# Second batch prepared two attention steps up, LayerNorm scale and offset applied to the transposed tile, filling and drain in new written-out orders

## The chip, the cores and the metric

The kernel runs on one core of one Trainium2 chip. The metric is device time in microseconds (us) of one execution. The five engines of the core are named as the profile names them: PE is TensorE (PEld its weight loads), DVE VectorE, ACT ScalarE, POOL GpSimd; SP is SyncE, which here only issues transfers. They run side by side, each through its own list of instructions in order, and wait for each other by semaphores.

## The reference

The input x is 2 batches x 1024 tokens x 128 channels. All arithmetic is float32.

```
# part 1: LayerNorm without scale, then attention over all 1024 tokens of a batch, one head of width 128
h = norm(x); q, k, v = h@Wq.T+bq, h@Wk.T+bk, h@Wv.T+bv       # q, k then turned by a rope table
x = x + softmax(q k^T / 8) v
# part 2: x = x + f(norm(x)), f = two layers of
h = shift_token(x)                     # upper half of the channels taken from the token before
q, k, v = split(h @ wqkv)              # 8 heads of 64
q, k = l2norm(q)*qs, l2norm(k)*ksc     # then rotary tables with decay
x = x + local_attention(q, k, v) @ wo  # windows of 64 tokens, each sees itself and the one before
h = norm(shift_token(x)) * ln_g + ln_b
a, g = split(h @ w1 + b1)
x = x + (a * gelu(g)) @ w2 + b2
```

## The kernel before, in words

The 2048 tokens are 16 tiles of 128 tokens, 8 per batch. Part 1 works on 4 groups of 4 tiles (groups 0 and 1 are the first batch, 2 and 3 the second). Part 2 works on a number g from 0 to 31: tile g%16, layer g//16.

Every engine's list is written out by hand, in five stretches. (1) The start loads, normalises and transposes the groups of the first batch, and makes keys, queries and values of them. (2) The attention (`attend`) has steps j = 0 to 9: PE does at step j the scores of tile j-1 (`run_S`: six products of 128x512, from operands split in a rounded and a rest part, L320 to L322), the transposes of the probabilities of tile j-2 (`run_T`, L1832) and the product with the values of tile j-3 (`run_AV`, L1839). In between come the pieces of the second batch: `transposes` (L1791), `projection` (L1797) and `values_out` (L1803) on PE, `normalise` (L1144) and `keys`, `queries`, `values_in` on DVE, the copies `transposed` (L751) and the rounding `high` (L756) on ACT, the rests `low` (L503) on POOL. (3) The filling is a list of single pieces, `run_X(g)`, that ends the attention (tiles 7 to 15) while it starts part 2. (4) `stream` repeats one fixed order for 20 steps, one tile of part 2 a step. (5) The drain is again a list of single pieces.

ACT also rounds the weights in stretch 2 (`wqkv_h`, L793, at steps 2 and 3; `w1_h`, L796, at step 4), and POOL takes their rests (L524, L528). A tile x1 of part 1 is finished on DVE (`run_x1`); four of them are aggregated, POOL takes the inverse root (`second_rstd`: L518, L338) and scales a tile (`run_xs`, L534). SP then moves the tile, shifted by one token, into `h_r` (`run_Dh`, three transfers), and PE transposes it (`run_hT`, L1952). That is how part 2 begins.

LayerNorm scale and offset of part 2 go into the weights before: POOL multiplies w1 by ln_g (`w1g`, L622), and PE multiplies w1 by ln_b in 12 products of one column (L1869), which DVE adds to b1 (L1246). The normalised tile `hn` is transposed by PE (`run_hnT`, L1940); ACT copies it rounded to `hnTh` (L811), DVE takes the rest `hnTl` (L1416), and PE multiplies both with w1 (`up0` to `up2`).

PSUM has 8 banks; which bank a piece uses stands in `BANK`, and for single pieces of the lists in `PLACED`. Before a piece of PE, the list has the waits for the bank's last reader.

Of the kernel before, what the change touches and what calls it, by code (L numbers as in the profile page):

```python
# [27 lines left out]
P = 128  # L28
# [36 lines left out]
    AV={7: 6, 8: 4, 9: 7, 10: 7, 11: 7, 12: 5, 13: 4, 14: 5, 15: 1},  # L65
    S={0: 0, 1: 2, 2: 0, 3: 2, 4: 0, 5: 2, 6: 0, 7: 2, 8: 0, 9: 2, 10: 2, 11: 0, 12: 6, 13: 4, 14: 6, 15: 6},
    T={8: 0, 9: 2, 10: 6, 11: 0, 12: 4, 13: 4, 14: 0, 15: 2},
    hT={0: 4, 1: 1, 2: 6, 3: 4, 4: 1, 5: 0, 6: 0, 7: 7, 8: 4, 9: 3, 31: 5},
    hnT={0: 7, 1: 1, 2: 1, 3: 4, 24: 0, 25: 7, 26: 4, 27: 5, 28: 6, 29: 2, 30: 4, 31: 0},
    k={0: 5, 1: 4, 2: 5, 3: 3, 4: 1, 5: 3, 6: 5, 9: 4, 30: 7, 31: 1},  # L70
    kT={0: 5, 1: 2, 2: 5, 3: 6, 4: 3, 5: 2, 6: 4, 7: 3, 28: 4, 29: 3, 30: 0, 31: 1},
    oT={1: 6, 2: 2, 3: 2, 4: 3, 5: 6, 6: 7, 27: 0, 28: 2, 29: 7, 31: 0},
    pT0={0: 3, 1: 3, 2: 0, 3: 3, 4: 5, 5: 0, 6: 7, 7: 2, 30: 6, 31: 6},
    pT1={0: 5, 1: 5, 2: 1, 3: 1, 4: 3, 5: 5, 27: 7, 28: 6, 29: 7, 30: 1, 31: 5},
    pv0={0: 5, 1: 0, 2: 0, 3: 3, 4: 2, 5: 6, 6: 2, 27: 3, 28: 2, 30: 6, 31: 6},
    pv1={0: 2, 1: 4, 2: 5, 3: 2, 4: 7, 5: 2, 6: 1, 27: 0, 28: 6, 29: 4, 30: 7, 31: 4},
# [67 lines left out]
def build(nc, d, out):  # L144
    ctx = ExitStack()
    with ctx:
# [28 lines left out]
        b1 = sb("b1", [HK, DEPTH, 2, HC])  # L175
        w2 = sb("w2", [HK, DEPTH, HC, P])
# [43 lines left out]
        lng, lnb = (mid[:, MID - 16 + n * DEPTH:MID - 16 + (n + 1) * DEPTH] for n in range(2))  # L220
# [3 lines left out]
        w1g = spot(5468, [P, DEPTH, 2, HE])  # L224
# [33 lines left out]
        s_eye, s_pack, s_mid, s_w1, s_xpos, s_wqkv, s_w2 = (sem("s_" + n) for n in "eye pack mid w1 xpos wqkv w2".split())  # L258
# [7 lines left out]
        s_wg = sem("s_wg")  # L266
        s_bpe = sem("s_bpe")
# [36 lines left out]
        d_ag, d_hn, d_hnTl, d_u0, d_u1, d_u2, d_xo = (sem(f"d_{n}") for n in "ag hn hnTl u0 u1 u2 xo".split())  # L304
# [72 lines left out]
        def _(sp):  # L377
# [104 lines left out]
            run_Dout(23)
            run_Dout(24)
# [10 lines left out]
        def _(gp):  # L494
# [2150 lines left out]
```

## Time and profile before

| | us |
|---|---|
| median of 3 runs (lowest, highest) | 413.46 (411.38, 413.87) |
| the profiled execution | 413.62 |
| its span, first to last instruction | 411.8 |
| PE busy in the span | 397.8 |
| DVE, ACT, POOL busy | 331.2, 323.0, 301.4 |

The profiled execution is one run; its span is 1.8 us shorter than its time, which holds the start and the end of the launch. Times in the rows are us from the start of the span. A matmul's end is modelled, and the next one starts before it.

### The profile page before, as it was taken

What the parts mean: (1) busy time and instruction counts of PE and PEld (TensorE: products, weight loads), DVE (VectorE), ACT (ScalarE), POOL (GpSimd) and SP (SyncE); (2) the same over time, 40 slices, a digit from 0 to 9 for tenths busy, and PEclk for the clock granted to TensorE, in tenths of its full rate; (3) what the DMA queues carried; (4) which work ended last, traced back from release to release, by engine and by line L of the source; (5) the groups of instructions that cost most, each with busy time, mean ns of one, the idle gap of its engine ahead of it and who ended that gap; (6) DMA issues with size and microseconds to landing.
All of it is one profiled execution on the core that took longest, in us unless ns stands there. A gap on an engine that the chain in (4) does not pass through costs nothing.

```text
span 411.8 us, 12213 instructions
## 1 busy us (share of the span) xinstructions
PE 397.8 (97%) x4489; PEld 353.3 (86%) x4489; DVE 331.2 (80%) x862; ACT 323.0 (78%) x693; POOL 301.4 (73%) x334
## 2 busy tenths in 40 slices
PE   3999979999999999999999999999999999999997
PEld 3688878888998988999989898989898999989887
DVE  5685656998788877988888889888989888887765
ACT  2287544587687679989898998989898989898953
POOL 2249875978396876997877878788888888889331
PEclk9999998999999999999999999999999999999999
DMA  8800001001312011111111211211222122211111
GB/s 264 356 8 0 2 10 38 9 8 42 68 38 64 20 30 40 40 43 39 42 40 40 45 41 43 44 42 41 53 45 51 40 47 47 48 42 45 40 29 40
DMA packets 29843, 20.86 MB, mean 51 GB/s; under 512 B 20326, under 2 KB 24550, under 8 KB 29528
## 3 DMA queue, kind: packets, MB, share of 16 engines
q1 hardware_dynamic: 29496, 19.69, 19.0%
q8 instruction: 36, 0.59, 0.6%
q10 hardware_dynamic: 288, 0.39, 0.3%
q14 instruction: 23, 0.19, 0.2%
HBM read 6.43 MB, written 1.05 MB: 18 GB/s over the span
## 4 chain that ended last, share of the span: by engine, by line
PE 89%; ACT 3%; DMA 3%; DVE 2%; SPq 1%; issue 1%; POOL 1%; ACTq 0%; POOLq 0%; DVEq 0%
PE ps L320 10%; PE ps L322 9%; PE ps L321 9%; PE ps L1905 8%; PE ps L1929 7%; PE ps L1894 7%; PE ps L1979 6%; PE ps L1839 5%; PE ps L1987 3%; PE ps L2007 3%; PE ps L2025 3%; PE ps L1921 3%; PE ps L1946 3%; PE ps L1832 3%; PE ps L1888 3%; PE ps L1797 2%
## 5 line engine op out<-in xcount | busy, mean ns | idle before, releaser
L802 ACT ACTIVATE arena<-ps,arena,yy 128x128 f32<-128x128 f32 x256 | 93.5, 469 | 14.7 <-DVE arena L1270 14.4
L338 POOL TENSOR_TENSOR yy<-mm,minus_half 128x17 f32<-128x17 f32 (+2 forms) x36 | 100.1, 2781 | 3.0
L1265 DVE TENSOR_REDUCE arena<-ps 128x4 f32<-128x512 f32 x64 | 43.2, 678 | 12.7 <-PE ps L1894 12.4
L1252 DVE TENSOR_TENSOR arena<-ps,xtab 128x512 f32<-128x512 f32 x64 | 43.8, 684 | 7.2 <-PE ps L322 6.2
L557 POOL TENSOR_TENSOR arena<-arena 128x512 f32<-128x512 f32 x32 | 41.0, 1282 | 6.6 <-DVE arena L1255 6.3
L562 POOL TENSOR_TENSOR arena<-arena 128x512 f32<-128x512 f32 x32 | 40.9, 1278 | 5.2 <-DVE arena L1255 5.1
L1255 DVE TENSOR_TENSOR arena<-ps,xtab 128x512 f32<-128x512 f32 x64 | 43.5, 680 | 0.0
L320 PE MATMUL ps<-wqkv_h,qh 128*128 128x512 f32 x96 | 43.1, 449 | 0.0
L1404 DVE TENSOR_REDUCE mm<-arena 128x16 f32<-128x1024 f32 x32 | 38.7, 1209 | 0.4 <-ACT arena L886 0.2
L1905 PEld LDWEIGHTS ps<-arena 128*64 128x64 f32 x1024 | 32.6, 137 | 6.5 <-issue 5.7
L322 PE MATMUL ps<-wqkv_h,ql 128*128 128x512 f32 x96 | 38.0, 396 | 0.0
L321 PE MATMUL ps<-wqkv_l,qh 128*128 128x512 f32 x96 | 37.8, 393 | 0.0
L1905 PE MATMUL ps<-arena 128*64 128x65 f32 x1024 | 37.3, 225 | 0.4 <-DMA arena<-arena 0.4
L540 POOL TENSOR_TENSOR arena<-arena,yy 128x512 f32<-128x512 f32 x32 | 33.5, 1046 | 3.1 <-POOL yy L338 2.9
L1929 PE MATMUL ps<-wo,arena 128*128 128x128 f32 x256 | 34.3, 277 | 0.9 <-ACT arena L858 0.9
L1894 PE MATMUL ps<-arena 64*64 64x128 f32 x1024 | 33.4, 269 | 0.0
L1929 PEld LDWEIGHTS ps<-wo,arena 128*128 128x128 f32 x256 | 31.1, 191 | 1.6 <-issue 0.9
L1894 PEld LDWEIGHTS ps<-arena 64*64 64x64 f32 x1024 | 30.1, 133 | 2.3
L1839 PEld LDWEIGHTS ps<-arena 128*128 128x128 f32 x256 | 30.1, 192 | 1.4 <-issue 1.1
L1839 PE MATMUL ps<-arena 128*128 128x128 f32 x256 | 31.3, 275 | 0.0
L320 PE MATMUL ps<-kTh,w_h 128*114 128x256 f32 x96 | 29.3, 306 | 0.1
L1276 DVE SCALAR_TENSOR_TENSOR arena<-ps,b,arena 114x256 f32<-114x256 f32 (+1 forms) x48 | 21.7, 476 | 9.6 <-ACT arena L872 8.4
(142 smaller groups left out, 1098.3 us busy)
## 6 DMA issues: line engine op xcount, KB each, us to landing
arena<-arena SPq DMA_DIRECT2D x64, 130.0 KB, 2.3
arena<-in_wqkv SPq DMA_DIRECT2D x1, 1536.0 KB, 12.8
arena<-in_xpos SPq DMA_DIRECT2D x1, 1024.0 KB, 9.8
arena<-xs SPq DMA_DIRECT2D x32, 32.0 KB
out<-x_in SPq DMA_DIRECT2D x16, 64.0 KB, 1.6
arena<-xs SPq DMA_DIRECT2D x32, 31.8 KB
arena<-x2s SPq DMA_DIRECT2D x30, 32.0 KB
arena<-x2s SPq DMA_DIRECT2D x30, 31.8 KB
```

The source lines that it names most:

```text
L320: eng.matmul(o, hi, wh, start=start, stop=False)
L321: eng.matmul(o, hi, wl, start=False, stop=False)
L322: return eng.matmul(o, lo, wh, start=False, stop=stop)
L338: gp.tensor_tensor(y, x, minus_half[:, 0:x.shape[1]], ALU.pow).then_inc(done, 1)
L802: last = act.activation(pr[:, s % 2, b, c, :], ps[:, bank("sc", g)[b], c * P:(c + 1) * P], ACT.Exp, bias=nb[:, s, b * HP + c:b * HP + c + ...
L1252: dve.tensor_tensor(qk[:, r, a, :].rearrange("p (h c) -> p h c", h=H), ps[:, b, :].rearrange("p (h c) -> p h c", h=H), xtab[:, 2 * a, row: ...
L1255: return dve.tensor_tensor(halves(t2[:, a, :]), halves(ps[:, b, :])[:, :, ::-1, :], xtab[:, 2 * a + 1, row:row + 1, :].rearrange("p o (b c ...
L1265: return dve.tensor_reduce(out=mx[:, s, b * HP:(b + 1) * HP], in_=ps[:, bank("sc", g)[b], :].rearrange("p (c n) -> p c n", c=HP), axis=AX. ...
L1839: last = pe.matmul(ps[:, bank("AV", g), 0:P], paT[:, g % 2, c * P:(c + 1) * P], va[:, g // TB * TB + c, :], start=(c == 0), stop=(c == TB ...
L1894: last = pe.matmul(ps[W * w:W * (w + 1), bank("sc", g)[b], c * P:(c + 1) * P], qT[rows, s % 2, c, W * w:W * (w + 1)], kT[rows, c, s * P + ...
L1905: last = pe.matmul(ps[W * w:W * (w + 1), bank, c * (DH + 1):(c + 1) * (DH + 1)], prT[:, b, c, W * w:W * (w + 1)], v[:, s, h, :], start=Tru ...
L1929: last = pe.matmul(ps[:, bank("wo", g), 0:P], oT[:, s % 2, c, :], wo[:, g // T, c, :], start=c == 0, stop=c == HP - 1)
```

## The change

1. The second batch is prepared earlier. `normalise(2)` stands before the attention, `normalise(3)` at its step 1; transposes and keys of groups 2 and 3 move from steps 4 and 5 to 2 and 3, the queries from 6 and 7 to 4 and 5, the values from 8 and 9 to 6 and 7. `transposes` waits tile by tile. The projection of the queries of group 1 moves behind the first scores.
2. ln_g and ln_b no longer go into the weights: `w1g`, the 12 products and the add to b1 are gone. POOL copies `ln_gb` and b1. ACT writes `hnTh` as an Identity activation with scale and bias per partition, DVE first writes the scaled tile `hn_f` (tensor_scalar from PSUM), then subtracts `hnTh` from it.
3. wqkv is loaded in two halves, the first before the rotary table. One slot of `v_own` is set to zero, and ACT waits at tile 3 for a transfer of it.
4. `PLACED` and the lists of filling and drain are new on all engines; the steps of `stream` are the same, but for which waits of the filling its first step repeats.

```diff
 PLACED = dict(
-    AV={7: 6, 8: 4, 9: 7, 10: 7, 11: 7, 12: 5, 13: 4, 14: 5, 15: 1},
+    AV={7: 7, 8: 0, 9: 7, 10: 0, 11: 4, 12: 0, 13: 5, 14: 7, 15: 3},
...
+            sp.dma_start(wqkv[:, 0, :], d["wqkv"][:, 0, :]).then_inc(s_wqkv[0], 16)
             sp.dma_start(xpos[:, :, :, :], d["xpos"]).then_inc(s_xpos, 16)
-            sp.dma_start(wqkv[:, :, :], d["wqkv"]).then_inc(s_wqkv, 16)
+            sp.dma_start(wqkv[:, 1, :], d["wqkv"][:, 1, :]).then_inc(s_wqkv[1], 16)
...
             low(1, kTl[:, group(0)], kT32[:, 0, :], kTh[:, group(0)], s_kh, s_kl[0])
-            gp.wait_ge(s_kl[1], 1)
-            low(2, ql[:, group(1)], qT32[:, 1, :], qh[:, group(1)], s_qh, s_ql[1])
             gp.wait_ge(s_mid, 16)
-            gp.wait_ge(s_w1, 16)
-            for l in range(DEPTH):
-                gp.tensor_scalar(w1g[:, l], w1[:, l], lng[:, l:l + 1], 1.0, ALU.mult, ALU.mult).then_inc(s_wg, 1)
+            gp.tensor_copy(ln_gb[:, :], ln_in).then_inc(s_gb, 1)
+            gp.tensor_copy(b1[:].rearrange("p l a c -> p (l a c)"), b1_in).then_inc(s_b1, 1)
...
                 for n in range(3):
                     weights_low(l, n)
+                if l == 0:
+                    gp.wait_ge(s_kl[1], 1)
+                    low(2, ql[:, group(1)], qT32[:, 1, :], qh[:, group(1)], s_qh, s_ql[1])
...
             second_rstd(0)
-            low(4, ql[:, group(3)], qT32[:, 1, :], qh[:, group(3)], s_qh, s_ql[3])
             run_xs(0)
             run_xs(1)
+            low(4, ql[:, group(3)], qT32[:, 1, :], qh[:, group(3)], s_qh, s_ql[3])
+            run_xs(2)
             table(0, 1)
-            run_xs(2)
+            second_rstd(1)
             table(1, 1)
...
             def astep(j):
-                if j in (4, 5):
-                    transposed(j - 2, 7)
+                if j in (2, 3):
+                    transposed(j, 7)
...
+                if j in (3, 4):
+                    high(j - 1, kT32, kTh, s_ak, s_kh)
                 if j in (5, 6):
-                    high(j - 3, kT32, kTh, s_ak, s_kh)
-                if j in (7, 8):
-                    high(j - 5, qT32, qh, s_aq, s_qh)
+                    high(j - 3, qT32, qh, s_aq, s_qh)
...
-                act.activation(hnTh[:, s, :], ps[:, bank("hnT", g), 0:P], ACT.Copy).then_inc(a_hnTh, 1)
+                act.activation(hnTh[:, s, :], ps[:, bank("hnT", g), 0:P], ACT.Identity,
+                               bias=ln_gb[:, DEPTH + l:DEPTH + l + 1], scale=ln_gb[:, l:l + 1]).then_inc(a_hnTh, 1)
...
-                dve.tensor_tensor(hnTl[:, s, :], ps[:, bank("hnT", g), 0:P], hnTh[:, s, :].bitcast(F32), ALU.subtract).then_inc(d_hnTl, 1)
+                dve.tensor_scalar(hn_f[:, :], ps[:, bank("hnT", g), 0:P], ln_gb[:, l:l + 1], ln_gb[:, DEPTH + l:DEPTH + l + 1],
+                                  ALU.mult, ALU.add).then_inc(d_hnf, 1)
+                need(dve, d_hnf, g + 1)
+                dve.tensor_tensor(hnTl[:, s, :], hn_f[:, :], hnTh[:, s, :].bitcast(F32), ALU.subtract).then_inc(d_hnTl, 1)
...
             def astep(j):
+                if j == 1:
+                    need(pe, s_aq, 1)
+                    projection(1, 0, 6, s_apq)
+                if j in (2, 3):
+                    need(pe, s_av, 1)
+                    need(pe, s_ak, j)
+                    transposes(j, 7)
                 if j in (4, 5):
-                    need(pe, s_b1, 1)
-                    need(pe, s_ak, j - 2)
-                    transposes(j - 2, 7)
+                    need(pe, s_ak, 4)
+                    need(pe, s_aq, j - 2)
+                    projection(j - 2, 0, 7, s_apq)
...
-                if j == 2:
...
-                                last = pe.matmul(ps[0:HK, 7, n:n + 1], w1[:, l, a, c * HK:(c + 1) * HK], lnb[:, l:l + 1],
-                                                 start=True, stop=True)
...
-                if j in (4, 5):
-                    projection(j - 2, 1, 7, s_apk)
+                if j in (2, 3):
+                    projection(j, 1, 7, s_apk)
```

PE in the attention, from the second half of the scores of tile 1 on; first before, then changed (L1869 are the products for the bias, L1832 and L1837 the transposes of tile 0's probabilities, L1798 the transposes of group 2, L1804 its projection):

```order
L320 MATMUL ps<-kTh,qh 128x512
L321 MATMUL ps<-kTl,qh 128x512
L322 MATMUL ps<-kTh,ql 128x512
L1869 MATMUL ps<-arena 114x1 x12
L1832 MATMUL ps<-eye_z,arena 128x128 x8
```

```order
L321 MATMUL ps<-kTh,qh 128x512
L322 MATMUL ps<-kTl,qh 128x512
L323 MATMUL ps<-kTh,ql 128x512
L1798 MATMUL ps<-eye_z,arena 128x128 x4
L1837 MATMUL ps<-eye_z,arena 128x128 x8
L1804 MATMUL ps<-arena 128x512
```

The products for the bias are gone, and transposes and key projection of group 2 stand around the first transposes of probabilities.

ACT at the same place, from the first exponentials on; first before, then changed (L774 and L776 are the exponentials of a tile, L768 and L770 the copy of its transposed probabilities, L756 and L758 the rounding of keys or queries, L793 and L795 that of wqkv, L751 and L753 the copy of a transposed group):

```order
L774 ACTIVATE arena,den<-ps,nbias 128x1024
L768 ACTIVATE arena<-ps 128x1024
L774 ACTIVATE arena,den<-ps,nbias 128x1024
L756 ACTIVATE qh<-arena 128x512
L793 ACTIVATE wqkv_h<-arena 128x1536
L768 ACTIVATE arena<-ps 128x1024
```

```order
L776 ACTIVATE arena,den<-ps,nbias 128x1024
L753 ACTIVATE arena<-ps 128x512
L770 ACTIVATE arena<-ps 128x1024
L776 ACTIVATE arena,den<-ps,nbias 128x1024
L758 ACTIVATE qh<-arena 128x512
L795 ACTIVATE wqkv_h<-arena 128x1536
L753 ACTIVATE arena<-ps 128x512
L770 ACTIVATE arena<-ps 128x1024
```

The copies of groups 2 and 3 (L753) now stand here, that of group 3 behind the rounding of wqkv.

POOL at the end of the attention; first before, then changed (L503 and L505 are the rests of queries, of group 2 and then of group 3; L518, L338 and L520, L339 the inverse root for tiles 0 to 3; L534 and L536 the scaled tiles xs):

```order
L503 TENSOR_TENSOR ql<-arena,qh 128x512
L518 TENSOR_SCALAR nm<-mv 128x4
L338 TENSOR_TENSOR rstd<-var,minus_half 128x4
L503 TENSOR_TENSOR ql<-arena,qh 128x512
L534 TENSOR_SCALAR xs<-x_in,nm,rstd 128x128 x2
```

```order
L505 TENSOR_TENSOR ql<-arena,qh 128x512
L520 TENSOR_SCALAR nm<-mv 128x4
L339 TENSOR_TENSOR rstd<-var,minus_half 128x4
L536 TENSOR_SCALAR xs<-x_in,nm,rstd 128x128 x2
L505 TENSOR_TENSOR ql<-arena,qh 128x512
```

The first two scaled tiles now stand ahead of the last rest of queries.

## Rows read from the trace of the kernel before

**Rows 1.** Page, busy us of each engine, its share of the span, instructions.
```profile
PE 397.8 (97%) x4489; PEld 353.3 (86%) x4489; DVE 331.2 (80%) x862; ACT 323.0 (78%) x693; POOL 301.4 (73%) x334
```

**Rows 2.** Busy us by stretch: PE, PEld, DVE, ACT, POOL, granted clock, DMA, GB/s.
```profile
61.99:63.00 1.01, 1.01 (x3) 0.90 (x4) 0.22 (x2) 0.28 (x1) 1.01 (x2) 0.50 0.09 19
...
215.00:300.00 85.00, 85.00 (x1086) 76.39 (x1085) 74.16 (x191) 76.91 (x175) 69.29 (x75) 1.00 0.20 44
...
395.00:411.80 16.80, 13.98 (x125) 12.96 (x124) 9.86 (x33) 5.64 (x14) 2.77 (x7) 1.00 0.09 25
```

**Rows 3.** Waits of PE: who for whom, us in total, times, longest.
```profile
PE ps L1952 <- DMA arena<-xs: 2.3, 1, 2.3
...
PE ps L1832 <- ACT arena L774: 0.9, 1, 0.9
PE ps L1929 <- ACT arena L858: 0.9, 2, 0.7
```

**Rows 4.** PE in order of time: start, us, line, [idle before, releaser].
```profile
17.34 0.59 PE L320 MATMUL ps<-kTh,qh 128*128 128x512 f32 x1
...
20.31 2.46 PE L1869 MATMUL ps<-arena 128*114 128x1 f32 x24
22.64 1.07 PE L1832 MATMUL ps<-eye_z,arena 128*128 128x128 f32 x8
...
26.01 1.06 PE L1832 MATMUL ps<-eye_z,arena 128*128 128x128 f32 x8 [0.91 <-ACT arena L774]
...
57.76 1.95 PE L1839 MATMUL ps<-arena 128*128 128x128 f32 x16
61.99 0.44 PE L1952 MATMUL ps<-eye_z,arena 128*128 128x128 f32 x1 [2.28 <-DMA arena<-xs]
62.09 0.77 PE L320 MATMUL ps<-kTh,qh 128*128 128x512 f32 x1
...
64.79 0.58 PE L320 MATMUL ps<-wqkv_h,qh 128*128 128x512 f32 x1
```

**Rows 5.** POOL in order of time, end of the attention.
```profile
50.80 1.27 POOL L503 TENSOR_TENSOR ql<-arena,qh 128x512 fp32r<-128x512 f32 x1 [0.98 <-ACT qh L756]
...
52.21 1.04 POOL L338 TENSOR_TENSOR rstd<-var,minus_half 128x4 f32<-128x4 f32 x1
55.81 1.28 POOL L503 TENSOR_TENSOR ql<-arena,qh 128x512 fp32r<-128x512 f32 x1 [2.57 <-ACT qh L756]
57.07 0.87 POOL L534 TENSOR_SCALAR xs<-x_in,nm,rstd 128x128 f32<-128x128 f32 x2
```

**Rows 6.** ACT in order of time, first steps of the attention.
```profile
24.67 1.11 ACT L774 ACTIVATE arena<-ps,nbias 128x1024 f32<-128x1024 f32 x1
...
26.27 1.49 ACT L793 ACTIVATE wqkv_h<-arena 128x1536 fp32r<-128x1536 f32 x1
...
31.02 0.61 ACT L751 ACTIVATE arena<-ps 128x512 f32<-128x512 f32 x1
```

**Rows 7.** DVE in order of time, the normalised tiles.
```profile
7.33 2.37 DVE L1144 TENSOR_SCALAR arena<-x_in,mv,rstd 128x128 f32<-128x128 f32 x8
...
26.47 3.22 DVE L1144 TENSOR_SCALAR arena<-x_in,mv,rstd 128x128 f32<-128x128 f32 x4
```

**Rows 8.** Groups of ACT instructions by shape: count | busy us, mean ns | idle before.
```profile
L802 ACT ACTIVATE arena<-ps,arena,yy 128x128 f32<-128x128 f32 x256 | 93.5, 469 | 14.7 <-DVE arena L1270 14.4
...
L811 ACT ACTIVATE kTh<-ps 128x128 fp32r<-128x128 f32 x32 | 9.1, 286 | 0.8 <-PE ps L1940 0.8
```

**Rows 9.** DVE, then POOL, in order of time in one step of the stream.
```profile
207.57 0.28 DVE L1416 TENSOR_TENSOR kTh<-ps,kTh 128x128 fp32r<-128x128 f32 x1
208.46 0.69 DVE L1265 TENSOR_REDUCE arena<-ps 128x4 f32<-128x512 f32 x1 [0.61 <-PE ps L1894]
...
207.70 3.08 POOL L338 TENSOR_TENSOR yy<-mm,minus_half 128x17 f32<-128x17 f32 x1
```

**Rows 10.** One line's instructions: ns shortest/median/longest, first and last start.
```profile
L1270 DVE SCALAR_TENSOR_TENSOR arena<-arena,yy x64: 131/152/965, 80.8 to 389.8; 128x4 f32<-128x4 f32 x64
```

More of the change, by code:

```diff
@@ L219, in build @@
         scales = mid[:, 4 * W:4 * W + 2 * DEPTH * DH].rearrange("p (a l c) -> p a l c", a=2, l=DEPTH)
-        lng, lnb = (mid[:, MID - 16 + n * DEPTH:MID - 16 + (n + 1) * DEPTH] for n in range(2))
+        ln_in = mid[:, MID - 16:MID - 16 + 2 * DEPTH]
         b1_in = mid[0:HK, MID - 12:MID]
@@ L257, in build @@
         s_x = [sem(f"s_x{n}") for n in range(3)]
-        s_eye, s_pack, s_mid, s_w1, s_xpos, s_wqkv, s_w2 = (sem("s_" + n) for n in "eye pack mid w1 xpos wqkv w2".split())
+        s_eye, s_pack, s_mid, s_w1, s_xpos, s_w2 = (sem("s_" + n) for n in "eye pack mid w1 xpos w2".split())
+        s_wqkv = [sem(f"s_wqkv{l}") for l in range(DEPTH)]
         s_rope = [sem(f"s_rope{n}") for n in range(2)]
@@ L1569, in _ @@
+            run_rc0(0)
+            run_nb0(1)
+            run_on0(0)
+            run_on1(0)
+            run_mx1(1)
+            run_hTl(4)
+            run_nb1(1)
+            run_qTc(2)
+            run_pq(3)
+            run_mv(9)
+            run_pk(3)
             run_mx(13)
             run_x1(11)
-            run_mv(9)
-            run_x2(1)
-            run_mv(10)
+            run_n2(3)
+            run_rc1(1)
+            run_on1(1)
+            run_mx1(2)
+            run_nb1(2)
+            run_mx0(2)
@@ L1574, in _ @@
+            run_rc0(1)
+            run_nb0(2)
+            run_pq(4)
+            run_x2(0)
+            run_on0(1)
+            run_pk(4)
+            run_qTc(3)
+            run_mv(10)
+            run_mx(14)
+            run_n2(4)
+            run_x1(12)
+            run_qTc(4)
+            run_mv(11)
+            run_x2(1)
+            run_mx(15)
+            run_bn(0)
+            run_hTl(5)
+            run_rc0(2)
+            run_rc1(2)
             run_ag(0)
-            run_mv(11)
+            run_on1(2)
@@ L1760, in _ @@
             run_hn_last(30)
-            run_u1(28)
+            run_u1(26)
             run_hn_last(31)
@@ new lines, in _ @@
+            pe.wait_ge(s_ax1, 9)
+            run_v(0)
+            pe.wait_ge(a_sqq, 1)
+            run_k(1)
+            run_v(1)
+            pe.wait_ge(a_sqk, 1)
+            run_AV(9)
+            pe.wait_ge(a_vc, 2)
+            run_qT(0)
+            pe.wait_ge(a_sqq, 2)
+            run_T(10)
+            pe.wait_ge(s_aex, 12)
+            run_S(12)
+            pe.wait_ge(s_ax1, 10)
+            run_hT(3)
+            pe.wait_ge(a_sqk, 2)
+            run_kT(0)
+            pe.wait_ge(s_apTa, 11)
@@ new lines, in _ @@
+            pe.wait_ge(d_on1, 2)
+            run_q(4)
+            run_wo(0)
+            pe.wait_ge(s_apTa, 13)
+            run_S(14)
+            pe.wait_ge(a_oTc, 1)
+            run_k(4)
+            pe.wait_ge(a_sqq, 5)
+            run_qT(3)
+            pe.wait_ge(d_on0, 2)
+            run_pT1(2)
+            pe.wait_ge(a_ex1, 3)
+            pe.wait_ge(d_x2, 1)
+            run_T(13)
+            pe.wait_ge(a_ex0, 3)
+            run_oT(1)
+            pe.wait_ge(a_pTc1, 3)
+            run_qT(4)
@@ new lines, in _ @@
+            pe.wait_ge(a_sqk, 5)
+            run_AV(12)
+            pe.wait_ge(s_apTa, 14)
+            run_wo(1)
+            run_pT0(2)
+            pe.wait_ge(a_oTc, 2)
+            run_hT(5)
+            pe.wait_ge(s_aex, 15)
+            run_S(15)
+            pe.wait_ge(a_pTc0, 3)
+            run_kT(3)
+            pe.wait_ge(d_qTc, 4)
+            run_pv1(2)
+            pe.wait_ge(d_x2, 2)
+            run_pv0(2)
+            pe.wait_ge(s_ax1, 13)
+            pe.wait_ge(a_kTc, 4)
+            run_sc(3)
@@ new lines, in _ @@
+            pe.wait_ge(a_sqq, 6)
+            run_wo(2)
+            pe.wait_ge(s_apTa, 15)
+            run_pT1(3)
+            run_pT0(3)
+            pe.wait_ge(d_qTc, 6)
+            run_hT(6)
+            pe.wait_ge(a_kTc, 5)
+            pe.wait_ge(s_ax1, 14)
+            run_sc(4)
+            pe.wait_ge(a_pTc0, 4)
+            run_pv1(3)
+            pe.wait_ge(d_x2, 3)
+            run_pv0(3)
+            pe.wait_ge(a_pTc1, 4)
+            run_hT(7)
+            pe.wait_ge(a_vc, 6)
+            run_k(6)
```

1233 lines of the change are left out of this document (557 added, 676 removed).

## The prediction, as it was put on record before the changed kernel ran

> **What bounds the kernel.** I read the page's busy times first: PE is busy in 397.8 of 411.8 us [rows 1]. Next the busy time by stretch: in the stream PE fills 85.00 of 85.00 us, while DVE has 74.16 and ACT 76.91 [rows 2]. So the 20 steps of the stream can only become slower, and what can be gained lies where PE waits or works on what is dropped. Third the list of PE's waits: 2.3 us for the first shifted tile of part 2, 0.9 for the exponentials of tile 1, 0.9 in two pieces for a copy of ACT ahead of wo [rows 3]. Last the timelines around these places, to see who made PE wait. The longest wait is a chain: POOL takes the inverse root at 52.21, then stands 2.57 us until ACT has rounded the last queries, does their rest at 55.81, and only at 57.07 begins to scale the first tiles [rows 5]. PE ends its last product with the values 1.95 us after 57.76 and gets the tile at 61.99 [rows 4]. After that wait the granted clock is 0.50, the lower of its two levels (1.2 GHz) [rows 2].
>
> The sum is made against the profiled execution: 413.62 us, span 411.8, the 1.8 between them taken as unchanged. The median of the runs, 413.46, is 0.16 lower.
>
> **The change, part by part.**
>
> *Start.* PE waits now for each normalised tile instead of four. Eight of them take 2.37 us [rows 7], 0.30 each, so the transposes can start three tiles, 0.9 us, sooner. What follows up to the first scores at 17.34 [rows 4] is a chain over DVE and ACT, which moves up with them. But the projection of the queries of group 1, which filled PE's wait for that chain, now stands behind the first scores and is done afterwards; it gives nearly all of it back. Between -0.8 and +0.1 I take -0.1.
>
> *Bias products.* The line L1869 has PE from 20.31 to 22.64 [rows 4]: -2.3, on PE's path. On POOL two small copies take the place of the products of w1 with ln_g; on DVE the add to b1 falls away. Neither is waited for there: 0.
>
> *Wait of 0.91 at 26.01* [rows 4]. Tile 1's exponentials start at 24.67 [rows 6], behind the copy of tile 0's transposed probabilities, which the bias products had pushed back. Those transposes now come near 20.8 (20.31 and the four transposes of group 2) instead of 22.64. The wait goes: -0.9.
>
> *New order of the second batch.* Transposes, projections and products of groups 2 and 3 are moved, not removed: 0 by themselves. What is late next is the copy of group 3. On ACT it stands behind the exponentials of tile 1, one rounding and the rounding of wqkv. In the trace these three run without a pause from 24.67 to 27.76 (26.27 and 1.49), 3.1 us, and a copy of a group takes 0.6 [rows 6]. PE needs the copy for the key projection of group 3 once it has the exponentials (1.11) and has made tile 1's transposes (1.06 [rows 4]). It waits 3.1 + 0.6 - 1.1 - 1.1: +1.5. Queued behind it on PE are the product with the values of tile 0 and everything after. I add 0.2 for the transposes of group 3, which now wait for DVE's keys of group 2 (0 if DVE is ahead). Bounds for both: 0, if ACT runs ahead, and 3, if the copy also waits for the second rounding of wqkv (1.49).
>
> DVE normalises group 3 in 3.22 us while POOL works, eight tiles in 2.37 when it doesn't [rows 7]; the change moves that to a stretch where POOL waits. DVE is not PE's limit there: 0.
>
> So the attention ends 2.3 + 0.9 + 0.1 - 1.7 = 1.6 us earlier: PE would reach the end of the product begun at 57.76 at about 58.1 instead of 59.7.
>
> *Wait for the first tile.* POOL's list up to the inverse root at 52.21 has one rest of queries more (like the 1.27 at 50.80) and a memset; it loses the two products for w1, and the 0.98 that it waited at 50.80 for ACT, whose rounding of those queries now comes two steps sooner [rows 5]. So the root comes between 50.5 and 53.5. It takes 1.04, and the tiles are scaled right behind it, since the rest of group 3's queries now stands later: at 51.5 to 54.6 instead of 57.07. From scaling to PE's transpose the trace has 61.99 - 57.07 = 4.9 us [rows 4, 5]. The tile is there at 56.4 to 59.5, while PE, which first does one more product with the values (1.95), comes to it near 60. The 2.28 us go: -2.3. Behind that rest now stands the third scaled tile; the queries it serves are first read by the scores of tile 12, many pieces later.
>
> *Clock.* The six products of a tile's scores take 64.79 - 62.09 = 2.70 us at 0.50; the twelve from 17.34 to 20.31 take 2.97, 1.49 for six [rows 4]. Without the wait I count the full clock: -1.2.
>
> *Filling.* The same pieces in another order. Of the two waits at wo, 0.9 [rows 3], the longer one, 0.7, is at the end of the filling, where a table load of ACT for gelu runs ahead of the copy; in the new list more products of PE stand between. -0.7. Bounds: -0.9 and, for new waits, +3 (some five late hand-overs, half to all of the 0.9 seen).
>
> *Scale and offset on the transposed tile.* No row has an Identity with two operands per partition. Its neighbours on ACT: a 128x128 copy takes 286 ns, a 128x128 exponential with scale and bias per partition 469 [rows 8]. I take the second: +0.18 us a tile. On DVE one more 128x128 instruction from PSUM, like the subtraction's 0.28 [rows 9], and a wait on itself: +0.35 a tile. Who waits: in the stream DVE stands 0.61 us behind the subtraction until the scores are there [rows 9], so 0.53 fits in this step; a step is 9.8 us long (two instructions a tile, 64 from 80.8 to 389.8 [rows 10]), so ACT's 85.00 - 76.91 = 8.1 us of idle time are 0.9 a tile. PE: 0. In the drain the last tiles have less cover; against that the transfer of the last tile's values, which PE waited for, is issued earlier. I take 0 for the drain. Bounds: -1, and +1.5: PE has 13.98 of the last 16.80 us [rows 2], so up to three tiles can lie bare.
>
> Sum: -1.6 - 2.3 - 1.2 - 0.7 = -5.8, to **407.8 us**.
>
> **Rivals.**
>
> *The new orders give back.* Filling and drain are new on five engines; if about five hand-overs come late by half to all of the 0.9 seen, 2 to 4.5 us are lost: 409.8 to 412.3. For it: the trace has just such waits [rows 3]. Against: before, only two of them were left in a list of this kind. Chance 0.20.
>
> *The clock falls at the new wait.* 0.91 us did not bring it down, 2.28 did [rows 4]; 1.5 lies between. It would cost about what it cost after 61.99: 407.8 + 1.2 = 409.0. Chance 0.10.
>
> *The wait only moves.* If the scaled tiles are late all the same (POOL held behind a rounding of ACT), 2.3 + 1.2 stay: 411.3. Chance 0.04.
>
> *Slower: the subtraction meets POOL.* It read PSUM and one tile in SBUF; now it reads two in SBUF. A DVE instruction of that kind is in the trace, 128x4, with 152 ns in the median and 965 at the longest [rows 10]: some are held 0.8 us. If the subtraction is held so at each step of the stream, DVE is 0.35 + 0.8 = 1.15 late, against 0.61 of cover: 0.54 x 20 = 10.8 us, 418.6. It decides from holds of about 0.55 us on the mean: the 5.8 gained are 0.29 a step, which with the 0.61 of cover less the 0.35 makes 0.55. Against: right behind the subtraction's place POOL runs the inverse root, 3.08 us from 207.70 [rows 9], started by the DVE reduction just ahead of it, and by the median in [rows 10] most of those instructions are not held. Chance 0.07.
>
> The same mechanism in full, each hold as long as POOL's instruction: the subtraction, coming at about 208.2, would wait for the root's end at 210.78, 2.6 us less the 0.26 of cover that is left, 20 times, 47 us: 455. The median of 152 ns speaks against it; chance 0.01. That is a rule of the Trainium skill (SBUF — State Buffer, SBUF: two separate sides): an instruction of VectorE with two inputs in SBUF and one of GpSimd that reads SBUF lock each other out for a whole instruction. The trace agrees with it only in part, with 965 ns at the longest.
>
> **The numbers.** Forecast 0.58, at 407.8 with its own range 405.4 to 409.3: below, the new waits of 1.7 don't appear and the drain gives 0.7; above, half of the drain's bound and a late hand-over. Rivals 0.20, 0.10, 0.04, and 0.07 with 0.01. The range 405.4 to 411.5 takes in the clock's case, that of the moved wait and most of the orders', and leaves out about 0.2. About 1% is what a measurement can tell: faster means below 409.3. Faster: 0.58 and 0.07 of the clock's case and 0.02 of the orders': 0.67. Same: 0.25. Slower: 0.08, the last rival in its two sizes.
>
> **What would show it.** Right: no wait of PE for the transfer of `xs`, granted clock 1.00 from the first scores to the end, the first transpose of part 2 near 60; a wait of about 1.5 us of PE for ACT's copy of a group near 26; PE without idle time in the stream; the Identity near 0.47, the subtraction near 0.28. Wrong: a 0.50 stretch after 26, several new waits of PE between 60 and 150, DVE instructions of the subtraction's line near 1 us.

## The result

The changed kernel takes 409.61 us in the median of 7 runs (409.48 to 410.77), the kernel before 413.46 (411.32 to 414.05, 7 runs). The ratio is 0.9933, with a 95% interval of 0.9905 to 0.9961: a gain of 0.67%, where 1.37% was forecast. The ratio goes by the means of the runs (409.99 and 412.74); the medians lie 0.93% apart, since the runs of the kernel before fall into two groups (411.3 to 412.3 and 413.1 to 414.2 us) and its median moves with how many fall into which. 409.61 lies in the range of 405.4 to 411.5, but by the means only half of the gain came, by the medians two thirds. It came nearest to the rival in which the new orders give back (409.8 to 412.3).

The profiled execution of the changed kernel took 410.69 us, span 408.8. The page's busy line answers to [rows 1]; PE has 2.8 us less of work, DVE 10.8 more:

```profile
PE 395.0 (97%) x4465; PEld 349.9 (86%) x4465; DVE 342.0 (84%) x893; ACT 327.8 (80%) x693; POOL 302.1 (74%) x335
```

Next the busy time by stretch, as in [rows 2]. The first stretch begins with the first tile of part 2 and takes in the scores behind it; the second lies in the stream, the third is the drain. The clock stays at 1.00, the full one, and PE still has no idle time in the stream:

```profile
60.25:62.53 2.28, 2.28 (x18) 2.05 (x17) 1.00 (x4) 1.38 (x3) 0.00 (x0) 1.00 0.02 5
212.00:297.00 85.00, 85.00 (x1087) 76.49 (x1086) 77.15 (x202) 78.23 (x176) 69.72 (x75) 1.00 0.20 44
392.00:408.80 16.80, 13.74 (x115) 12.53 (x110) 11.52 (x39) 6.75 (x15) 3.97 (x10) 1.00 0.09 25
```

The list of PE's waits answers to [rows 3] (L1943 are the transposes pT1, L1804 a projection, L1918 kT, L1902 values of part 2). The wait for xs is gone; new ones stand there, and behind the start the longest is for a DVE instruction:

```profile
...
PE ps L1943 <- DVE arena L1276: 1.4, 1, 1.4
PE ps L1804 <- ACT arena L753: 1.2, 1, 1.2
PE ps L321 <- issue: 1.0, 1, 1.0
PE ps L1918 <- POOL arena L542: 0.5, 1, 0.5
...
PE ps L1902 <- ACT arena L839: 0.4, 1, 0.4
...
PE ps L321 <- ACT arena L804: 0.2, 1, 0.2
PE ps L1837 <- ACT arena L776: 0.2, 1, 0.2
```

PE in order of time, to be read against [rows 4]: first scores, first transposes of probabilities, the wait for group 3's copy, the end of the attention, the first tile of part 2 (L1949), and the wait at the end of the filling.

```profile
17.50 0.47 PE L321 MATMUL ps<-kTh,qh 128*128 128x512 f32 x1 [1.04 <-issue]
...
22.02 1.07 PE L1837 MATMUL ps<-eye_z,arena 128*128 128x128 f32 x8 [0.22 <-ACT arena L776]
...
27.91 1.13 PE L1804 MATMUL ps<-arena 128*128 128x512 f32 x2 [1.22 <-ACT arena L753]
...
56.68 3.73 PE L1844 MATMUL ps<-arena 128*128 128x128 f32 x32
60.25 0.27 PE L1949 MATMUL ps<-eye_z,arena 128*128 128x128 f32 x1
...
165.46 0.66 PE L1943 MATMUL ps<-eye_z,arena 128*128 128x128 f32 x4 [1.37 <-DVE arena L1276]
```

Up to 60.25 all looks as forecast: the product that began at 57.76 begins at 56.68, two of them run on (x32), and the tile is there. The gain is lost behind that: the second product with w2 of the stream begins at 176.97 us, before at 179.48, only 2.5 us earlier. The changed kernel, then the kernel before:

```profile
176.97 0.94 PE L1976 MATMUL ps<-w,arena 114*128 114x128 f32 x6
```

```profile
179.48 0.94 PE L1979 MATMUL ps<-w,arena 114*128 114x128 f32 x6
```

This product serves as a mark below. From the first scores to it the trace before has 162.1 us, the changed kernel 159.5.

POOL at the end of the attention answers to [rows 5], ACT's rounding and the copy behind it to [rows 6]. The tiles xs are scaled 4.6 us earlier than before; the copy of group 3 (L753) waits for the end of the rounding (L795):

```profile
51.28 1.03 POOL L339 TENSOR_TENSOR rstd<-var,minus_half 128x4 f32<-128x4 f32 x1
52.48 0.88 POOL L536 TENSOR_SCALAR xs<-x_in,nm,rstd 128x128 f32<-128x128 f32 x2 [0.17 <-POOL rstd L339]
53.33 1.27 POOL L505 TENSOR_TENSOR ql<-arena,qh 128x512 fp32r<-128x512 f32 x1
```

```profile
25.90 1.48 ACT L795 ACTIVATE wqkv_h<-arena 128x1536 fp32r<-128x1536 f32 x1
27.27 0.58 ACT L753 ACTIVATE arena<-ps 128x512 f32<-128x512 f32 x1
```

### The profile page after: what moved, and what is told of

It reads as the page before. It is cut to its first block, busy times and chain, and to the rows that moved or that the text cites. A ratio compares the mean times of both kernels' runs of the same rounds, so it can differ in the third digit from the quotient of the medians.

```text
span 408.8 us, 12226 instructions
## 1 busy us (share of the span) xinstructions
PE 395.0 (97%) x4465; PEld 349.9 (86%) x4465; DVE 342.0 (84%) x893; ACT 327.8 (80%) x693; POOL 302.1 (74%) x335
## 3 DMA queue, kind: packets, MB, share of 16 engines
HBM read 6.43 MB, written 1.05 MB: 18 GB/s over the span
## 4 chain that ended last, share of the span: by engine, by line
PE 62%; ACT 2%; issue 1%; DVE 0%; POOL 0%; ACTq 0%
PE ps L1902 7%; PE ps L321 7%; PE ps L323 7%; PE ps L322 7%; PE ps L1976 6%; PE ps L1926 6%; PE ps L1891 5%; PE ps L1943 3%; PE ps L1918 3%; PE ps L2004 3%; PE ps L2022 3%; PE ps L1984 3%; PE ps L1885 2%; PE ps L1937 1%; ACT arena L804 1%
## 5 line engine op out<-in xcount | busy, mean ns | idle before, releaser
L339 POOL TENSOR_TENSOR yy<-mm,minus_half 128x17 f32<-128x17 f32 (+2 forms) x36 | 100.8, 2799 | 3.0
L564 POOL TENSOR_TENSOR arena<-arena 128x512 f32<-128x512 f32 x32 | 40.9, 1279 | 9.3 <-DVE arena L1255 9.2
L559 POOL TENSOR_TENSOR arena<-arena 128x512 f32<-128x512 f32 x32 | 41.0, 1282 | 2.0 <-DVE arena L1255 1.7
L1902 PEld LDWEIGHTS ps<-arena 128*64 128x64 f32 x1024 | 32.6, 137 | 6.1 <-issue 5.2
L1902 PE MATMUL ps<-arena 128*64 128x65 f32 x1024 | 37.2, 225 | 0.4 <-ACT arena L839 0.4
## 6 DMA issues: line engine op xcount, KB each, us to landing
arena<-in_xpos SPq DMA_DIRECT2D x1, 1024.0 KB, 10.8
```

The lines of the kernel that those rows point to most:

```text
L339: gp.tensor_tensor(y, x, minus_half[:, 0:x.shape[1]], ALU.pow).then_inc(done, 1)
L1902: last = pe.matmul(ps[W * w:W * (w + 1), bank, c * (DH + 1):(c + 1) * (DH + 1)], prT[:, b, c, W * w:W * (w + 1)], v[:, s, h, :], start=Tru ...
```

## The experiments

The median of the kernel before is 413.47, 411.96 and 413.13 us beside the three sets below, while the changed kernel has 409.61 and, in a later set, 409.67. So the other kernels are compared by their own medians, which lie closer together; the ratios are to the kernel before.

**1. One wait less in the new filling.** In the first step of the stream pT1(7) no longer waits for u0(2), whose bank it doesn't use.

```diff
                     need(pe, a_sqk, ahead("pT1", j, "k"))
-                    need(pe, d_u0, pairs(ahead("pT1", j, "up0")))
+                    if j > FIRST["pe"]:
+                        need(pe, d_u0, pairs(ahead("pT1", j, "up0")))
```

> The changed kernel, but in the first stream step PE no longer waits for u0(2) before the transposes pT1(7): their bank 0 was held by up1(2), whose reader u1(2) has long been done, and u0(2) belongs to bank 1, which pv0(7) waits for some 4 us later. Theory A (the early gain is given back by waits that the new filling order holds): the PE wait of 1.37 us at 163.8 is gone, the stream starts that much earlier, and the time falls by 1.0 to 1.4 us against the changed kernel, to 408.2 to 408.6 us (ratio to the kernel before 0.987 to 0.989). Theory B (the engines beside PE set the pace at the end of the filling, so the order of PE's waits changes nothing): the wait moves to pv0(7) or to the next scores, and the time stays at 409.6 us.

Measured: 408.57 us (408.24 to 409.37), ratio 0.9891 (0.9871 to 0.991): 1.0 us less than the changed kernel. PE around the place in this kernel, then DVE, where u0(2) is the second of the two:

```profile
162.83 0.27 PE L1937 MATMUL ps<-eye_z,arena 128*128 128x128 f32 x1
162.94 0.60 PE L1943 MATMUL ps<-eye_z,arena 128*128 128x128 f32 x4
```

```profile
163.54 0.88 DVE L1276 SCALAR_TENSOR_TENSOR arena<-ps,b,arena 113x256 f32<-113x256 f32 x2 [0.46 <-ACT arena L915]
```

pT1 now runs while DVE still works on u2(2) and u0(2), which wait for ACT's last gelu. Theory A holds here: a wait in the new list cost the time, and no work. Of the 1.37 us, 0.3 are lost again in the first step of the stream: its first two products with w2 are 8.85 us apart (165.88 and 174.73), in the changed kernel 8.52.

**2. The filling of the kernel before under the changed attention.** All five lists between attention and stream, the banks of that stretch and the waits that the first step of the stream repeats are taken from the kernel before; LayerNorm on the transposed tile and the drain stay the change's. POOL, as an example:

```diff
             second_rstd(0)
+            low(4, ql[:, group(3)], qT32[:, 1, :], qh[:, group(3)], s_qh, s_ql[3])
             run_xs(0)
             run_xs(1)
-            low(4, ql[:, group(3)], qT32[:, 1, :], qh[:, group(3)], s_qh, s_ql[3])
-            run_xs(2)
             table(0, 1)
-            second_rstd(1)
+            run_xs(2)
...
```

> The changed kernel (early second batch, LayerNorm on the transposed tile, new drain), but with the filling of the kernel before: its lists on PE, ACT, DVE, POOL and SP from the end of the attention to the stream, with its PSUM banks, POOL's run_xs behind the last rest of the queries too. Theory A (the new filling order gives back 2 to 2.3 us): the stream starts earlier than the changed kernel's by up to 2 us, time 407.3 to 408.5 us, if the gap before the first tile does not come back; if POOL's old order brings the gap of 2 us back, PE waits there and the time is 409.5 to 411. Theory B (whatever the order, the engines beside PE make the filling that long): stream start and time as in the changed kernel, 409.3 to 410 us.

Measured: 407.65 us (407.43 to 408.06), ratio 0.9867 (0.9847 to 0.9888): 2.0 us less than the changed kernel. PE's only wait from 55 to 172 us is the old one at wo:

```profile
PE ps L1925 <- ACT arena L862: 0.7, 1, 0.7
```

Even with POOL's old order the first tile isn't waited for: with the queries prepared two steps sooner, POOL does their last rest at 51.39 us and scales the tiles at 52.65, where the kernel before did so at 55.81 and 57.07 [rows 5]. The mark in the stream shows the same 2.0 us (157.5 us from the first scores, against 159.5):

```profile
173.94 0.94 PE L1975 MATMUL ps<-w,arena 114*128 114x128 f32 x6
```

So the early gain is real, and the new filling, its orders and banks together, gives 2.0 us of it back.

**3. One swap on POOL in the kernel before.**

```diff
             second_rstd(0)
-            low(4, ql[:, group(3)], qT32[:, 1, :], qh[:, group(3)], s_qh, s_ql[3])
             run_xs(0)
             run_xs(1)
+            low(4, ql[:, group(3)], qT32[:, 1, :], qh[:, group(3)], s_qh, s_ql[3])
```

> The kernel before with one change on POOL: run_xs(0) and run_xs(1) stand ahead of the last rest of the queries instead of behind it. Forecast's steps (wait for the first tile -2.3, clock -1.2): PE's wait of 2.28 us at 61.99 is gone, the granted clock stays at full speed, and the time is about 410.0 us (ratio 0.991 to 0.993); if the lower clock has nothing to do with the gap, 411.2. Theory B (such a gain is given back in the filling whatever its order): 412.5 us or more, with new PE waits between 65 and 165 us.

Measured: 409.39 us (408.99 to 410.25), ratio 0.9911 (0.9891 to 0.9931). The wait of 2.28 us is gone from PE's list, and one moved line is worth as much as the whole change. But 4 of the 6 runs still have a mean clock of 0.996. The windows of its trace show where: the full clock where [rows 2] has 0.50, and 0.50 right behind the one-column products for the bias, which begin at 19.58 (12 in the program, 24 in the trace):

```profile
19.58:22.50 2.92, 2.92 (x30) 2.92 (x29) 2.85 (x7) 1.21 (x2) 0.00 (x0) 0.98 0.16 59
22.70:25.60 2.90, 2.90 (x10) 2.17 (x8) 0.80 (x4) 2.14 (x4) 0.00 (x0) 0.50 0.01 3
59.25:62.00 2.75, 2.75 (x15) 2.23 (x14) 2.14 (x6) 0.95 (x4) 2.75 (x3) 1.00 0.08 18
```

They don't always do this. In the trace of the kernel before the same products end near 22.77, and the clock behind them is the full one:

```profile
22.70:25.60 2.90, 2.40 (x15) 1.79 (x14) 1.96 (x7) 1.85 (x2) 0.00 (x0) 1.00 0.01 3
```

**4. The changed kernel without scale and offset.** They are left out: the tile is copied and subtracted as before.

```diff
-                act.activation(hnTh[:, s, :], ps[:, bank("hnT", g), 0:P], ACT.Identity,
-                               bias=ln_gb[:, DEPTH + l:DEPTH + l + 1], scale=ln_gb[:, l:l + 1]).then_inc(a_hnTh, 1)
+                act.activation(hnTh[:, s, :], ps[:, bank("hnT", g), 0:P], ACT.Copy).then_inc(a_hnTh, 1)
...
-                dve.tensor_tensor(hnTl[:, s, :], hn_f[:, :], hnTh[:, s, :].bitcast(F32), ALU.subtract).then_inc(d_hnTl, 1)
+                dve.tensor_tensor(hnTl[:, s, :], ps[:, bank("hnT", g), 0:P], hnTh[:, s, :].bitcast(F32), ALU.subtract).then_inc(d_hnTl, 1)
```

> The changed kernel without LayerNorm scale and offset: hnTh is a plain copy and hnTl one subtraction out of PSUM, as in the kernel before; the multiply-add on DVE (31 or 32 of 0.40 us) is left out. Forecast's step (the new DVE work costs nothing, PE bounds the stream): 409.3 to 409.9 us, as the changed kernel. Rival (its work holds u0(2) and other pieces up at the end of the filling and in the drain): 1 to 1.5 us less, about 408.3 us.

Measured: 409.27 us (408.67 to 410.12), ratio 0.991 (0.9887 to 0.9932). The 1.4 us wait for u0(2) is still in PE's list, so the DVE work of LayerNorm is not its cause. By the medians the work costs 0.3 to 0.4 us; the spread of these runs doesn't tell that from nothing. The traces place a cost of 0.6 us behind the mark in the stream: 231.26 us from there to the end, against 231.85.

**5. The changed kernel again.**

> The changed kernel once more, as the yardstick for the runs beside it: 409.3 to 409.8 us in the median. Theory on the spread of its runs (409.5 and 410.5 to 410.8): the first products of the start take 1.06 us each until some moment between 12 and 14 us and 0.59 us from then on, and that moment differs from run to run. Where the profiled run's four slow products become six, the first scores should start 1.0 to 1.1 us later (17.5 instead of 16.4 us) and the span be longer by that.

Measured: 409.67 us (409.57 to 410.17), ratio 0.9935 (0.9912 to 0.9958). Its span is 407.7, and the first scores start at 16.33 instead of 17.50. The projections of the start in the first profiled execution of the changed kernel, and in this one:

```profile
9.90 4.76 PE L1804 MATMUL ps<-arena 128*128 128x512 f32 x6
```

```profile
9.97 3.71 PE L1804 MATMUL ps<-arena 128*128 128x512 f32 x6
```

The same six products take 1.05 us more in one execution than in the other. Taken one by one, five of them take 0.92 to 1.06 us in the first, only the first three 0.71 to 1.06 in the second, and the rest 0.59. The profile prints a granted clock of 1.00 for both, but the trace's own record of the clock begins only at 13.96 us in the first and at 11.90 in the second, each time with 1.00, and has nothing before. The products become fast at just that moment, in these two and in the nine other traces that have such a record (11.19 to 14.00 us). So the start runs slowly until the full clock is there, and that moment moves. It accounts for the 1.1 us between the two spans; the other runs have no trace.

**6. The rounding of wqkv where ACT idles.** POOL's weight rests are held until group 3 is normalised.

```diff
+            gp.wait_ge(s_xn, 4 * GT)
...
             high(0, qT32, qh, s_aq, s_qh)
+            need(act, s_wqkv[0], 16)
+            act.activation(wqkv_h[:, 0], wqkv[:, 0], ACT.Copy).then_inc(s_wh, 1)
...
-                if j in (2, 3):
+                if j == 3:
                     need(act, s_wqkv[j - 2], 16)
```

> The changed kernel with one ACT instruction moved: the first rounding of wqkv (1.48 us) stands before the attention, where ACT idles 4.5 us, instead of at step 2; POOL holds the weight rests back until group 3 is normalised. Theory of the forecast's new wait (ACT's copy of group 3 queues behind that rounding): PE's wait of 1.22 us at 27.9 is gone and the time falls by 1.0 to 1.2 us, to about 408.5 us. Rival (the time is given back in the filling, as most of the early gain of the change was): 409.3 us or more.

Measured: 408.36 us (408.3 to 408.83), ratio 0.9904 (0.9879 to 0.993). PE goes from tile 1's transposes to the projection without a wait, and 1.3 us go:

```profile
24.66 1.06 PE L1840 MATMUL ps<-eye_z,arena 128*128 128x128 f32 x8
25.57 1.12 PE L1807 MATMUL ps<-arena 128*128 128x512 f32 x2
```

A gain of the attention does carry through, then, even with the new filling.

**7. Old filling and a better start.** The kernel of experiment 2 with the edit of 6, and on POOL:

```diff
+            low(1, kTl[:, group(0)], kT32[:, 0, :], kTh[:, group(0)], s_kh, s_kl[0])
             first_rstd(2, slice(TB, T))
-            low(1, kTl[:, group(0)], kT32[:, 0, :], kTh[:, group(0)], s_kh, s_kl[0])
+            gp.wait_ge(s_xn, 3 * GT)
```

> The changed kernel with the filling of the kernel before (407.65 us), the first rounding of wqkv before the attention, and on POOL the rest of the keys ahead of the inverse root of the second batch, with the copies of offsets and masks held until group 2 is normalised. Theory (early waits carry through to the end, with a filling that holds no waits of its own): PE's wait of 1.22 us goes and the first scores start 0.5 us earlier, 405.9 to 406.5 us. Rival (this filling is now held up by something other than PE): 407.3 us or more.

Measured: 405.85 us (405.7 to 406.34), ratio 0.9843 (0.9817 to 0.9868). It is the fastest kernel of the study. The scores of its trace start at 16.63, so the half microsecond of the start didn't come; most of the 1.8 us against experiment 2 is the 1.3 of the rounding, and the rest isn't placed.

**8. The kernel before, first tiles early, without the bias products.** ln_b is left out.

```diff
-                    for l in range(DEPTH):
...
-                                last = pe.matmul(ps[0:HK, 7, n:n + 1], w1[:, l, a, c * HK:(c + 1) * HK], lnb[:, l:l + 1],
-                                                 start=True, stop=True)
...
-                    dve.tensor_tensor(b1[:].rearrange("p l a c -> p (l a c)"), b1_in,
-                                      ps[0:HK, 7, 0:DEPTH * 2 * HC], ALU.add).then_inc(s_b1, 1)
+                    dve.tensor_copy(b1[:].rearrange("p l a c -> p (l a c)"), b1_in).then_inc(s_b1, 1)
```

> The kernel before with POOL's run_xs(0) and run_xs(1) early (409.39 us), and now also without the 24 one-column products for ln_b and DVE's add (ln_b is left out of the bias; b1 is copied instead); all else, the second batch's place and the filling too, as before. Forecast's steps (bias products -2.3 us; with them goes the stretch at half clock that follows them in most runs): 406 to 407 us, with a granted clock of 1.0 in every run. Rival (the products only filled time in which PE would have waited for the first exponentials): 408.5 us or more, PE waiting for ACT before the first transposes of probabilities. Set against the old filling with the new attention (407.65 us), it tells what moving the second batch two steps up brought: nothing or a loss where this run is at 407.6 or below.

Measured: 408.96 us (408.02 to 409.51), ratio 0.9915 (0.9893 to 0.9937), the mean clock 1.00 in all 6 runs. Against 409.39 the 2.3 us of products, with the half clock behind them, are worth 0.4; by the two traces, from the first scores to the mark, 1.0 (157.6 and 158.6). The trace of this kernel has no record of the clock at all, so its 1.00 alone says nothing, but its score products behind that place take 0.39 us, as at the full clock, and 0.63 at 0.50 in the trace of experiment 3. The rival holds; PE, with the scores of tile 1 behind it, waits for tile 0's and then tile 1's exponentials (L773):

```profile
22.00 1.07 PE L1829 MATMUL ps<-eye_z,arena 128*128 128x128 f32 x8 [1.53 <-ACT arena L773]
...
25.38 1.07 PE L1829 MATMUL ps<-eye_z,arena 128*128 128x128 f32 x8 [0.92 <-ACT arena L773]
```

**9. The new filling, mended at three waits.** The edit of experiment 1, and:

```diff
             run_gl1(0)
+            run_vc(7)
             run_gl0(0)
             run_gl2(0)
-            run_vc(7)
...
-            run_hn(2)
             run_km(6)
+            run_hn(2)
...
-            pe.wait_ge(d_on0, 5)
-            run_hnT(2)
             pe.wait_ge(a_oTc, 5)
             run_kT(6)
             pe.wait_ge(a_ex0, 6)
             run_qT(6)
+            pe.wait_ge(d_on0, 5)
+            run_hnT(2)
```

> The changed kernel with its new filling, mended at its three longest waits of PE: pT1(7) no longer waits for u0(2) (1.37 us at 163.8); POOL runs km(6) ahead of hn(2), and PE kT(6) and qT(6) ahead of hnT(2) (0.5 us at 139.6); ACT copies vc(7) ahead of the second and third gelu (0.45 us at 146). If the cost of the new filling is the sum of these waits, 1.9 to 2.3 us go, and the time is 407.4 to 407.8 us, that of the old filling (407.65). Rival (its pieces cost more for another reason, and waits move on when one is taken out): 408.3 us or more, with new waits in the filling.

Measured: 408.55 us (408.38 to 409.1), ratio 0.9897 (0.9872 to 0.9921), no better than experiment 1. The two small waits moved a few pieces on. PE's waits from 55 to 172 us:

```profile
PE ps L2004 <- issue: 0.5, 1, 0.5
PE ps L1902 <- ACT arena L822: 0.5, 1, 0.5
PE ps L321 <- ACT arena L804: 0.3, 1, 0.3
```

By the windows PE idles 2.6 us from 55 to 170 in the changed kernel (run 5), 1.4 here and 0.8 with the old filling. The differences, 1.2 and 0.6, stand against 1.1 and 0.9 us between the medians.

**10. Mended filling with the start of experiment 7.**

> The kernel above (new filling, mended) with the early rounding of wqkv on ACT and POOL's order at the start as in the kernel at 405.85 us. If the parts add up, 405.6 to 406.2 us, the same as with the old filling. Rival (the new filling gives part of it back again): 406.8 us or more.

Measured: 407.08 us (406.73 to 407.62), ratio 0.9861 (0.9834 to 0.9888). The start is worth 1.5 us here, against 1.8 with the old filling, and the new filling stays 1.2 us behind the old one.

**11. Old drain as well.** The kernel of experiment 7 with the lists and banks of the drain of the kernel before.

> The kernel at 405.85 us (old filling, early rounding, POOL's order at the start) with the drain of the kernel before as well: only the attention and the LayerNorm on the transposed tile are then the change's. Forecast's step (drain 0, bounds -1 to +1.5): within 0.5 us of 405.85. If the new drain earns the 0.5 us by which the changed kernel is shorter from the stream's start to the end, and also pays for the multiply-add, 406.4 to 407 us.

Measured: 407.17 us (406.64 to 407.91), ratio 0.9863 (0.9837 to 0.9888): 1.3 us more. In the old order the products of the last tiles come to wait for DVE's subtraction, which now stands behind the multiply-add:

```profile
397.72 0.34 PE L320 MATMUL ps<-kTh,w_h 128*114 128x256 f32 x1 [0.77 <-DVE kTh L1426]
```

So the multiply-add does have a price in the drain, and the new drain pays it. The traces separate the two. From the mark in the stream to the end they have, in us:

| | scale and offset in w1, or left out | on the transposed tile |
|---|---|---|
| old drain | 232.35 (before) | 232.71 (11) |
| new drain | 231.26 (4) | 231.85 (changed) |

The work costs 0.4 to 0.6 us, and the new drain gives 0.9 to 1.1. By the medians the new drain gave 1.3.

## Why the prediction was wrong

It failed in one step, **Filling: -0.7**. It is +2.0 (experiments 2 and 5). I took from the list of the old waits the one that would go, and saw no new one, because the order alone doesn't show when a partner is done. The wait at wo did go. In its place came a wait of 1.37 us for a piece whose bank pT1(7) doesn't need (experiment 1, worth 1.0), and small ones that move on when they are taken out (9). Of the 0.9 us that stay after that, PE's idle time shows 0.6; which of the moved pieces or banks costs it is not shown. The bound of +3 and the rival were priced about rightly in their sum, but by luck: they count five late hand-overs of at most 0.9, and half of the loss is one wait, of 1.37. The chance of 0.20 was too small for a list that is new on five engines.

The kernel of experiment 2, at 407.65, lies 0.15 from the forecast, but it has the old filling, for which the forecast's own terms give 408.5. The other steps together came out 0.9 better than forecast, 0.5 of it in the drain, so that nearness is luck.

The other steps, in the prediction's order:

- *Start* (-0.1): the first scores move from 17.34 to 17.50 us in one execution and to 16.33 in the other. The bounds, -0.8 to +0.1, are left on both sides; what decides is when the full clock comes (5). Where it comes as late as in the trace before (14.00 and 13.96 us), the step is +0.16.
- *Bias products* (-2.3), *wait at 26.01* (-0.9) and *new order of the second batch* (+1.7) are right in their sum only: the last product with values begins 1.1 us earlier, or 2.2 (56.68 and 55.60, against 57.76), where -1.6 was forecast with the start; counted from the first scores it is 1.2 in both, where 1.5 was. The products were not on the path by themselves: without them PE waits for ACT's exponentials, 1.53 us for tile 0's and still 0.92 for tile 1's (8). So the wait at 26.01 did not come from the products. In the changed kernel the transposes and the projections of groups 1 and 2 stand there; 0.22 of the first wait is left (at 22.02), nothing of the second (at 25.62). By these traces the moved work fills the waits; that was the gain, and I had it at 0. The new wait measured 1.22 against 1.5, and is worth 1.3 (6).
- *Wait for the first tile* (-2.3): right; L1949 follows without a pause. In the kernel before one swap on POOL brings it (3); in the changed one the queries' earlier place is enough (2).
- *Clock* (-1.2): it stays at 1.00 in every run of the changed kernel, right. But a second fall was missed, right behind the one-column products (3): by their mean clock 4 of 6 runs have it, and none reads lower without the products (8). One trace shows the place, and in the trace before the same products are not followed by it, so they are the likely cause but not the whole condition.
- *Scale and offset*: ACT's Identity takes 463 ns in the median (0.47 forecast), DVE's multiply-add 0.40 us (0.28), the subtraction 0.29. In the stream PE shows no idle time for it. In the drain I had 0; it is -0.5, the net of a cost of 0.4 to 0.6 and a gain of the new order of 0.9 to 1.1 (4, 11).

One line of the changed kernel decides on the rival in which the subtraction meets POOL (ns shortest, median, longest), and a piece of DVE's and POOL's timelines shows the mechanism (L559 and L564 add two tiles in SBUF):

```profile
L1423 DVE TENSOR_TENSOR kTh<-hn_f,kTh x32: 291/293/1159, 130.7 to 401.0; 128x128 fp32r<-128x128 f32 x32
```

```profile
130.67 1.16 DVE L1423 TENSOR_TENSOR kTh<-hn_f,kTh 128x128 fp32r<-128x128 f32 x1
...
132.38 1.16 DVE L1423 TENSOR_TENSOR kTh<-hn_f,kTh 128x128 fp32r<-128x128 f32 x1
```

```profile
130.40 1.28 POOL L564 TENSOR_TENSOR arena<-arena 128x512 f32<-128x512 f32 x1 [2.51 <-DVE arena L1255]
...
132.12 1.27 POOL L559 TENSOR_TENSOR arena<-arena 128x512 f32<-128x512 f32 x1
```

The subtraction ends just behind POOL's addition, 0.15 us in the two shown, so it is held by it, but in 4 of 32 tiles only (1.16, 1.16, 0.77 and 0.55 us), all in the filling. In the stream it stands beside the inverse root and takes 0.29 us. The rule of the Trainium skill that was weighed (SBUF — State Buffer, SBUF: two separate sides) is borne out beside POOL's additions and not beside its inverse root, which reads SBUF too. The same shows in [rows 7], which I read wrongly: of the eight tiles that I took for undisturbed, four stand beside POOL's inverse root (1.04 us from 7.50) and take 0.34 us like the others, so it is not POOL's working as such that held the four at 26.47.

What stays open: why the full clock comes at another moment in each execution, when the clock falls behind the one-column products, and what makes the runs of the kernel before differ by up to 2.9 us.

## What to carry to other kernels

Time gained early in a kernel is kept only if the lists behind it are as tight as before: when an order is new on several engines, price it by swapping the old one back in, and give "it gives something back" more chance than a reading of the order suggests. Work that seems to lie on the path may only fill a wait; ask what its engine would wait for without it. And look for the one wait before moving many pieces: a single swap on POOL brought here as much as the whole change.

## What the runs showed of the hardware

- 12 one-column products (24 in the trace) within 2.46 us, with PE busy all the time, are followed by a granted clock of 0.50 in the trace of experiment 3, where 4 of 6 runs have a mean clock of 0.996; without them all 6 read 1.00 (8). In the trace of the kernel before the same products are followed by 1.00. The Trainium skill (TensorE: Matmul & The Clock Gate, section Part 1: The HAM clock gate (the "warmup" mystery)) ties the lower level to an idle PE; here PE counts as busy, 2.92 of 2.92 us.
- A wait of PE of 1.22 or 1.37 us is not followed by a lower clock in the trace of the changed kernel; that of 2.28 us before the first tile is [rows 2, 4].
- Six equal products at the start took 4.76 or 3.71 us (5): about 1.06 us each until the record of the granted clock begins, with 1.00, at 13.96 or 11.90 us, and 0.59 from then on. For the time before, the 1.00 that the profile prints has no record behind it.
- A 128x128 subtraction of two tiles in SBUF took 0.29 us alone and 1.16 beside a POOL addition of 1.27; beside POOL's inverse root (3.08), 0.29.
